# A recommendation tower on one core: the first ids spread by TensorE, and the last transposes placed between products

### What is the reference?

```
e = stack([tbl_f[ids[:, f]] for f in range(26)], axis=1)     # 512 x 26 x 128
c = concatenate([dense[:, None, :], e], axis=1)              # 512 x 27 x 128
x = einsum('bfd,bgd->bfg', c, c)[:, iu, ju]                  # 351 pairs of every sample
h = concatenate([dense, x, dense], axis=1)                   # 607 columns
h = maximum(h @ W_top1 + b_top1, 0)                          # 512 columns
h = maximum(h @ W_top2 + b_top2, 0)                          # 256 columns
y = h @ W_top3
```

### What does the change do?

The ids of the first unit are loaded as one row of 2 KB by ScalarE's queue, ahead of the index load. VectorE casts the row to fp32r, TensorE multiplies a row of ones by it, which puts it on 128 partitions of PSUM, and ScalarE copies that to the ids' place as int32. Ten groups are transposed ahead of units, one after the last unit, and the other five after given banks of earlier tiles' products; ScalarE makes all the copies of groups, and VectorE makes none. The groups use PSUM banks 4 to 7 throughout, the products four banks where they used three. The output row uses the space of the id row.

```diff
-BEFORE_UNIT = [[], [], [(0, 0)], [(0, 1), (0, 2)], [(0, 3), (1, 0)], [(1, 1)], [(1, 2), (1, 3)]]
+BEFORE_UNIT = [[], [], [(0, 0), (0, 1)], [(0, 2), (0, 3)], [(1, 0), (1, 1)], [(1, 2), (1, 3)], [(2, 0), (2, 1)]]
+AFTER_UNITS = [(2, 2)]
+AFTER_BANK = {(0, 2): (2, 3), (1, 2): (3, 0), (1, 6): (3, 1), (2, 4): (3, 2), (2, 6): (3, 3)}
...
-        GRAM_BANKS = 3
+        GRAM_BANKS = 4
...
         def group_bank(n):
-            k = 4 + n % 4 if n < 2 * NQ else 3 + n % 2
-            return bank[:, k, :].rearrange("p (f b) -> p f b", b=P)
+            return bank[:, 4 + n % 4, :].rearrange("p (f b) -> p f b", b=P)
...
+            nc.vector.memset(ones[:].bitcast(fp32), 1.0).then_inc(ids0_ready, 1)
+            dve.wait_ge(ids0_in, 16)
+            nc.vector.tensor_copy(ids0[:], ids0_i[:]).then_inc(ids0_ready, 1)
...
-                dve.wait_ge(ids_in[k % IDS_RING], 16 * (k // IDS_RING + 1))
+                if k == 0:
+                    dve.wait_ge(ids0_kept, 1)
+                else:
+                    dve.wait_ge(ids_in[k % IDS_RING], 16 * (k // IDS_RING + int(k % IDS_RING > 0)))
...
-            keep_group(2, 0)
             dve.wait_ge(wd_in, 16)
             nc.vector.tensor_tensor(wd[:, 0, :], wd[:, 0, :], wd[:, 1, :], ALU.add).then_inc(wd_ready, 1)
-            keep_products(0)
-            keep_group(2, 1)
...
-            keep_products(3)
+            for t in range(NT):
+                keep_products(t)
...
                     nc.scalar.copy(
                         gs[0:S * F, t % 2, :, :, S * j:S * (j + 1)],
                         gram_bank(i).rearrange("p (b g s) -> p s g b", s=S, g=F)).then_inc(gs_act, 1)
+                    if (t, j) in AFTER_BANK:
+                        keep_group(*AFTER_BANK[t, j])
...
+            act.dma_start(ids0_i[:], oh_ids[:, 0:BATCH]).then_inc(ids0_in, 16)
             act.dma_start(idx[:], idx_dram).then_inc(idx_in, 16)
-            to, from_ = ids_of(0)
-            act.dma_start(to, from_).then_inc(ids_in[0], 16)
+            act.wait_ge(ids0_spread, 1)
+            nc.scalar.copy(ids_all[:, 0, 0:BATCH], bank[:, 7, :]).then_inc(ids0_kept, 1)
             round_unit(0)
...
             keep_unit(len(UNITS) - 1)
+            for t, q in AFTER_UNITS:
+                keep_group(t, q)
...
-                if t < 2:
-                    pe.wait_ge(kept_act, NQ * (t + 1))
-                else:
-                    pe.wait_ge(kept_dve, NQ * (t - 1))
+                pe.wait_ge(kept, NQ * (t + 1))
                 for j in range(NBANK):
...
                     last.then_inc(gram_done, 1)
+                    if (t, j) in AFTER_BANK:
+                        transpose_group(*AFTER_BANK[t, j])
...
+            pe.wait_ge(ids0_ready, 2)
+            nc.tensor.matmul(bank[:, 7, :], ones[:], ids0[:], start=True, stop=True).then_inc(ids0_spread, 1)
             pe.wait_ge(ident_ready, 1)
...
-            transpose_group(2, 0)
-            products(0)
-            transpose_group(2, 1)
-            products(1)
-            transpose_group(2, 2)
-            transpose_group(2, 3)
-            products(2)
-            transpose_group(3, 0)
-            transpose_group(3, 1)
-            transpose_group(3, 2)
-            transpose_group(3, 3)
-            products(3)
+            for t, q in AFTER_UNITS:
+                transpose_group(t, q)
+            for t in range(NT):
+                products(t)
             top_layers(0)
             top_layers(1)
```

More of the change, by code:

```diff
@@ L89, in dlrm_tower @@
         one_hot = sb("one_hot", [P, OH_RING, 2 * BATCH], f32r)
+        ids0_i = sb("ids0_i", [1, BATCH], i32)
+        ids0 = sb("ids0", [1, BATCH], f32r)
+        ones = sb("ones", [1, P], f32r)
         row_no_i = sb("row_no_i", [P, 2, CMAX], i32)
@@ L104, in dlrm_tower @@
         h2 = sb("h2", [P, N2, 3 * P])
-        y = sb("y", [1, BATCH])
+        y = ids0_i[:, :].bitcast(fp32)
         ps = ctx.enter_context(nc.psum_tensor("ps", [P, 8 * 512], fp32))
         bank = ps[:, :].rearrange("p (k n) -> p k n", k=8)
-        GRAM_BANKS = 3
+        GRAM_BANKS = 4
         idx_in = sem("idx_in")
@@ L116, in dlrm_tower @@
         ids_in = [sem(f"ids_in{i}") for i in range(IDS_RING)]
+        ids0_in = sem("ids0_in")
+        ids0_ready = sem("ids0_ready")
+        ids0_spread = sem("ids0_spread")
+        ids0_kept = sem("ids0_kept")
         numbers_cut = sem("numbers_cut")
@@ L132, in dlrm_tower @@
         transposed = sem("transposed")
-        kept_act = sem("kept_act")
-        kept_dve = sem("kept_dve")
+        kept = sem("kept")
         gram_done = sem("gram_done")
@@ L299, in _ @@
                     table_rest(k + 1, i, h)
[L301 to L305, removed]
             def keep_products(t):
@@ L366, in keep_group @@
                 nc.scalar.copy(group_places(t, q), group_bank(n)[:, 0:len(GROUPS[q]), :]
-                               .rearrange("p f (g s) -> p f g s", s=S)).then_inc(kept_act, 1)
+                               .rearrange("p f (g s) -> p f g s", s=S)).then_inc(kept, 1)
             def keep_products(t):
@@ L421, in transpose_group @@
                 pe.wait_ge(rows_in[t][q], 16 * len(GROUPS[q]))
[L422 to L429, removed]
+                if n >= 4:
+                    pe.wait_ge(kept, n - 3)
                 for i in range(len(GROUPS[q])):
```

### Where does the old version spend its time?

How to read it: one execution, slowest core, us unless ns; L and a number is a source line. 1 busy time by engine, 2 the same in 40 slices (tenths; PEclk the granted TensorE clock), 3 DMA queues, 4 the chain that set the end, 5 groups by cost and what they waited for, 6 DMA issues and landing times.

```text
span 118.6 us, 1693 instructions
## 1 busy us (share of the span) xinstructions
PE 104.9 (88%) x620; PEld 83.9 (71%) x620; DVE 70.1 (59%) x117; ACT 37.9 (32%) x70; POOL 58.3 (49%) x68
## 2 busy tenths in 40 slices
PE   0059799999999999999988999789879999999992
PEld 0037457687888887888868999789669755553891
DVE  0078999999999999998745344634633302012111
ACT  4245273290580760800612333113113110101212
POOL 4577777777777777777777677620000000000000
PEclk9999999999999999999999999999999999999999
DMA  3899989989597779961122115352232032000000
GB/s 91 234 401 356 316 271 321 278 287 331 146 377 264 229 210 303 234 175 51 44 58 58 44 51 152 100 142 72 70 122 61 0 110 76 4 0 0 6 0 0
DMA packets 10623, 17.92 MB, mean 151 GB/s; under 512 B 4687, under 2 KB 6353, under 8 KB 10614
## 3 DMA queue, kind: packets, MB, share of 16 engines
q1 hardware_dynamic: 8530, 13.82, 36.2%
q0 software_dynamic: 1792, 3.67, 11.2%
q10 hardware_dynamic: 292, 0.32, 1.0%
HBM read 16.31 MB, written 1.50 MB: 150 GB/s over the span
## 4 chain that ended last, share of the span: by engine, by line
PE 78%; DVE 11%; DMA 5%; issue 4%; ACT 1%; ACTq 0%; DVEq 0%
PE ps L453 21%; PE ps L520 17%; PE ps L516 17%; PE ps L478 9%; PE ps L491 6%; DVE one_hot L296 5%; DMA space<-in_oh_ids 5%; PE ps L431 4%; PE ps L476 3%; DVE table_lo L272 3%; DVE e_t L304 2%; DVE space L313 1%; PE ps L498 1%; PE ps L500 1%; ACTq L397 0%
## 5 line engine op out<-in xcount | busy, mean ns | idle before, releaser
L255 POOL DMA_INDIRECT rows<-in_tbl,idx x56 | 57.0, 1017 | 18.8 <-issue 16.8
L516 PE MATMUL ps<-one_hot,table_hi 128*128 128x512 f32 x102 | 42.0, 412 | 8.3 <-DVE one_hot L296 7.9
L296 DVE TENSOR_SCALAR one_hot<-space,row_no 128x1024 fp32r<-128x1024 int32 (+1 forms) x60 | 38.9, 685 | 6.8 <-DMA space<-in_oh_ids 5.1
L520 PE MATMUL ps<-one_hot,table_lo 128*128 128x512 f32 x102 | 40.8, 400 | 0.2 <-DVE table_lo L272 0.2
L516 PEld LDWEIGHTS ps<-one_hot,table_hi 128*128 128x128 f32 x102 | 19.7, 193 | 14.7 <-issue 7.2
L453 PE MATMUL ps<-e_t 128*108 128x108 f32 x256 | 25.1, 259 | 1.7 <-DVE e_t L304 1.7
L453 PEld LDWEIGHTS ps<-e_t 128*108 128x108 f32 x256 | 24.7, 175 | 2.2 <-DVE e_t L304 2.2
L520 PEld LDWEIGHTS ps<-one_hot,table_lo 128*128 128x128 f32 x102 | 19.7, 193 | 4.4 <-DVE table_lo L272 0.7
L354 ACT CAST table_hi<-space 128x512 fp32r<-128x512 f32 (+1 forms) x24 | 14.2, 646 | 24.7 <-PE ps L520 16.3
L313 DVE COPY space<-ps 108x432 f32<-108x432 f32 x16 | 9.7, 608 | 15.7 <-PE ps L453 15.7
L272 DVE TENSOR_TENSOR table_lo<-space,table_hi 128x512 fp32r<-128x512 f32 (+1 forms) x24 | 16.9, 709 | 0.0
(11 more groups left out here) (24 smaller groups left out, 22.3 us busy)
## 6 DMA issues: line engine op xcount, KB each, us to landing
space<-in_tbl SPq DMA_DIRECT2D x8, 448.0 KB, 5.2
space<-in_oh_ids SPq DMA_DIRECT2D x5, 512.0 KB, 6.3
space<-in_tbl SPq DMA_DIRECT2D x3, 576.0 KB, 3.9
fold<-space SPq DMA_DIRECT2D x16, 91.1 KB
rows<-in_tbl,idx POOLq DMA_INDIRECT x56, 4.0
space<-in_tbl SPq DMA_DIRECT2D x12, 64.0 KB, 4.9
w<-in_w SPq DMA_DIRECT2D x1, 702.0 KB
z<-fold SPq DMA_DIRECT2D x4, 156.0 KB
```

The lines of the kernel that those rows point to most:

```text
L255: nc.gpsimd.indirect_dma_start(out=rows[:, t, n, :], out_offset=None, in_=tables[f], in_offset=bass.IndirectOffsetOnAxis(ap=idx[:, t, f:f ...
L296: nc.vector.tensor_scalar(one_hot[:, n % OH_RING, 0:n_ids], ids_all[:, k % IDS_RING, 0:n_ids], row_no[:, by, c:c + 1], None, ALU.is_equal) ...
L516: nc.tensor.matmul(bank[:, 2 * (k % 2) + i, :], table_hi[:, k % 2, i, rows_c], picked, start=c == 0, stop=False)
L520: last = nc.tensor.matmul(bank[:, 2 * (k % 2) + i, :], table_lo[:, k % 2, i, rows_c], picked, start=False, stop=c == CHUNKS[k] - 1)
```

### What were the times without the change?

| what | before |
|---|---|
| median of three runs | 119.7 us |
| the profiled execution's own time | 120.4 us |
| span of its trace | 118.6 us |
| TensorE matmul (PE) busy | 104.9 us, 88% of the span |
| VectorE (DVE) busy | 70.1 us, 59% |
| ScalarE (ACT) busy | 37.9 us, 32% |
| GpSimd (POOL) busy | 58.3 us, 49% |
| share of PE in the chain that ended last | 78% |

### What happened to the run time?

The kernel now needs 3.4% more time.

The kernel after the change takes 124.84 us (median of four runs, 123.30 to 126.31) against 119.69 us (119.52 to 119.81) for the kernel before, measured beside it: a ratio of 1.0336, 95% interval 1.0275 to 1.0397. The ratio and its interval are formed from the two executions with the higher mean clock (0.985 and 0.986, at 123.3 and 124.1 us); the other two, the profiled one among them, had 0.972 and 0.973. The profiled execution took 125.58 us, with a span of 123.8 us.

A forecast was written before the change was run, and what follows sets the result against it. TensorE was taken as the bound from 22 us on. A start 0.9 us earlier and removed product waits, half given back to a wait for z, put the top layers 2.2 us earlier: 117.5 us, range 116.6 to 118.7.

The forecast's parts named there:

- two groups of them (0.87 us) earlier: Transposes on TensorE: the same ones remain after the change, with two groups of them done earlier, 0.87 us.
- the way to a slower kernel: Last gather, issued at 76.91 us, shifts 0.4 us, lands after 8.4 us; z comes at 95.0; time 121.5 us; slower 0.05.
- The wait for z: Ahead of the top layers: z 8.3 us after tile 2's products, TensorE waits some 2 us, top layers start at 91.0.
- what the products gained: Waits around the products go: tile 2's end near 82.6 us rather than 83.8, tile 3's near 89 rather than 93.2.
- The start: First unit's ids by a 2 KB row: ready near 5.2 us, 1.4 us earlier, of which 0.9 us is counted.

### Why was the prediction wrong?

I forecast 117.5 us; the kernel took 124.84 us against 119.69 before.

**The main cause.** The change moves the transposes of two gathered tables, group (1, 3), from ahead of the seventh unit of one-hot products to ahead of the sixth, and TensorE gets there before the rows have landed. The second gather of the group is issued at 40.48 us, just after 1.7 MB of weights (issued from 38.11 to 39.4 us), and takes 10.4 us to land. In the profiled execution TensorE waits 4.0 us, and the twelve matmuls behind the wait run at 0.43 us each instead of 0.23, which is 2.4 us more at a granted clock of 0.50. With this one group put one unit later, the kernel took 120.52 us: 4.3 us of the 5.15 us loss are gone (the fastest runs say the same, 118.43 against 123.30). With the old load of the first ids and the new order of groups, it took 121.28, 124.78 and 125.53 us in three of four runs, so the order makes a loss by itself.

**The step that failed.** I wrote that the same transposes remain, "two groups of them (0.87 us) earlier", and that TensorE is the bound from 22 us on but for a few short waits. The sum has no term for the landing of the rows that the groups moved ahead of earlier units need: it was put at nothing without a reason, and measured 4.0 us of wait and 2.4 us of half clock behind it. The trace of the kernel before had the number: the same gather, issued at 40.11 us, took 8.3 us there and landed at 48.4. Its group was not transposed until about 57 us, so the lateness cost nothing. The new place asks for it at 46.9 us, which with the old landing is already a wait of 1.5 us; the gather was then issued 0.4 us later and took 2.1 us longer. I named a late gather as the way to a slower kernel (121.5 us), but the last one, issued at 76.91 us; in the kernel after it landed in 3.3 us and was not waited for.

**That the weights do it.** With the weights issued from 31.75 us on, one unit earlier, the last gather of (1, 3) took 6.7 us instead of 10.4 and TensorE no longer waited for it, but it waited 3.3 us for group (1, 1), whose last gather took 8.0 us instead of 4.9. The kernel took 123.11 us (119.52 to 126.48). In the one trace of it the slow landing follows the weights; the tables and ids of the last unit, on the same queue, may add to it. The Trainium skill's page "DMA: Bandwidth & Descriptors", section "Queues, rings and completion order", says that each DMA engine takes its queue rows in turn, a whole packet from each; the trace agrees in so far as the gathers went on beside the weights, with 19% of the engines' time against 71% from 38 to 52 us. That turn-taking is what delayed the late gather is not shown: in the 2 us around its issue, 40 to 42 us, the gathers had 0.6% against 76%.

**The clock.** I left it out. In the kernel before, waits of 0.5 to 1.0 us between the last unit and the top layers left the granted clock at 1.00. Waits of 4.0, 3.3, 3.2, 3.0, 2.6 and 2.2 us in the traces of the later kernels went with 0.50 for some us, falling in the wait or up to about 1 us behind it; one of 2.5 us did not. The Trainium skill's page "TensorE: Matmul & The Clock Gate", section "Part 1: The HAM clock gate (the "warmup" mystery)", says that the throttled state is the default and that activity releases it; the fall of the clock in the 4.0 us wait, the twelve slow matmuls behind it, and full speed after them, agree.

**The wait for z: right, but under-priced.** I expected half of what the products gained to go to a new wait ahead of the top layers, z being ready 8.3 us after tile 2's products. It was 8.7 us (about 89.45 to 98.17) in the kernel after and, with (1, 3) put later, 9.4 us (82.2 to 91.64). In the latter kernel tile 3's products ended at 88.44 us, against my 89, and the top layers began at 91.64, against 91.0. So that part of the sum held, but the first matmuls behind the wait, at the half clock, took 1.76 us more than the next ones of their kind: this kernel took 120.52 us, no faster than the 119.73 of the one before beside it. With three matmul pairs that need no z put into the wait, it took 117.79 us against 120.09, and the clock stayed full in the three runs of 117.0 to 118.3. That this is close to the 117.5 forecast is luck: it needed two edits that the forecast did not have.

**The start: right.** I allowed 1.4 us for the first ids and kept 0.9 of it. The ids came 2.6 us earlier (first compare at 4.03 instead of 6.63 us), of which 1.45 went to a wait for the second unit's ids, and 1.4 us were left at the third unit. The spread alone, in the kernel before, gave 118.69 us against 119.73, 1.0 us: the 0.9 was well sized, though the ids came earlier than I had reckoned.

**What stays open.** The waits differ from run to run: the kernel after took 123.3 to 126.3 us, and where matmuls with no use were put ahead of (1, 3), the trace shows a wait of 2.2 us for group (1, 2) instead. How the half clock shares the loss with the wait was read from one trace of each kernel, and the kernel meant to price it, with matmuls put into the wait for the gather, had twice the work meant and took 126.65 us. The fourth products bank and the copies by ScalarE were not tried by themselves; they are also in the kernel with (1, 3) put later, where 4.3 us of the loss are gone.

### What carries over to other kernels?

Before a consumer of a DMA is moved forward, read the landing of that very transfer in the old trace, not the median of its kind: a transfer that is late but asked for later still is invisible in the list of waits. Look at what bulk loads are issued around a small gather: here those beside 1.7 MB of weights took some 7 to 10 us, and moving the weights moved the victim. When waits are squeezed out in the middle of a chain, follow the chain to the next DMA round trip and put independent work there at once: the idle time comes back at that place, and with it perhaps the lower clock.

### What did the runs show of the hardware that was not expected?

- Single-table gathers of 128 rows landed in anything from 2.4 to 10.4 us in one execution; the slowest was issued 1.1 us after the last of 1.7 MB of weights from another queue.
- Behind a wait of 2.2 us TensorE's granted clock fell to 0.50 in two traces, while 2.5 us in another left it at 1.00. In the kernel after, the fall came some 3 us into the wait of 4.0 us, and the lower clock lasted 6.8 us. With the matmuls put ahead of (1, 3) it came about 1 us after a wait of 2.2 us had ended, while TensorE was busy again.
- A single row of 2 KB, whose issue began at 0.74 us, could be read at 2.04 us; the broadcast of the same ids to 128 partitions took 5.35 us.
- An fp32 matmul of 512 columns by the identity was recorded as two, about 0.43 us apart at the full clock; one of fp32r in the units was recorded once, 0.23 us from the next.
